# Node stages of a four-layer graph network, two tiles at a time as rows in the accumulator

**Trace summary.** How to read it: one execution, slowest core, us unless ns; L and a number is a source line. 1 busy time by engine, 2 the same in 40 slices (tenths; PEclk the granted TensorE clock), 3 DMA queues, 4 the chain that set the end, 5 groups by cost and what they waited for, 6 DMA issues and landing times. The chain is left out here.

```text
span 9318.5 us, 112711 instructions
## 1 busy us (share of the span) xinstructions
PE 5342.7 (57%) x17403; PEld 3566.6 (38%) x17404; DVE 5992.1 (64%) x11869; ACT 3369.0 (36%) x10505; POOL 5971.7 (64%) x5944
## 2 busy tenths in 40 slices
PE   0023155555576766577756655565757775577772
PEld 0011044444333332344435434444644443444441
DVE  9989344444699999666667744444356665655556
ACT  0001033332344444688852200000168886133331
POOL 4787777775688887677751157775067775177772
PEclk9999977776677777777768777777877776677775
DMA  1011133334100000445550023333045554244544
GB/s 30 1 15 33 51 104 105 105 105 87 37 11 12 11 11 7 123 133 132 132 100 20 28 83 105 104 105 81 24 113 132 132 132 101 79 131 130 130 130 93
DMA packets 396569, 744.27 MB, mean 80 GB/s; under 512 B 136784, under 2 KB 217696, under 8 KB 395808
## 3 DMA queue, kind: packets, MB, share of 16 engines
q0 software_dynamic: 254432, 564.71, 24.3%
q1 hardware_dynamic: 142016, 178.33, 6.8%
HBM read 685.83 MB, written 56.81 MB: 80 GB/s over the span
## 5 line engine op out<-in xcount | busy, mean ns | idle before, releaser
L689 POOL DMA_INDIRECT pass_g<-tab,pass_stage x3328 | 3166.6, 952 | 1187.0 <-issue 1011.6
L710 PE MATMUL pass_agg<-pass_msg,pass_oh 128*128 128x260 f32 (+2 forms) x6656 | 2525.7, 546 | 796.9 <-ACT pass_msg L659 429.1
L760 DVE TENSOR_TENSOR acc<-acc,pass_agg 128x260 f32 (+2 forms) x4160 | 1762.5, 424 | 1561.2 <-PE pass_agg L710 1138.1
L710 PEld LDWEIGHTS pass_agg<-pass_msg,pass_oh 128*128 128x128 f32 x6656 | 1717.6, 274 | 1481.9 <-ACT pass_msg L659 508.0
L659 ACT ACTIVATE pass_msg<-pass_g,pass_msg 128x64 f32<-128x64 f32 (+1 forms) x7488 | 1954.0, 351 | 10.2
L161 POOL DMA_INDIRECT by_dst<-mamba_spay,mamba_sidx x782 | 1014.8, 1298 | 255.3 <-issue 227.9
L199 POOL DMA_INDIRECT by_src<-place_spay,place_sidx x782 | 829.7, 1061 | 310.7 <-issue 237.6
L689 POOL DMA_INDIRECT pass_g<-table,pass_stage x832 | 788.9, 948 | 269.5 <-issue 253.3
L710 PE MATMUL pass_agg<-pass_g,pass_oh 128*128 128x258 f32 x1664 | 611.0, 545 | 480.6 <-DMA pass_g<-tab,pass_stage 427.0
L698 PE MATMUL pass_ed<-pass_edb,pass_ohT 128*128 x2520 | 340.9, 185 | 776.2 <-issue 677.7
L1157 PE MATMUL mamba_pY<-mamba_hC,ident 128*128 128x448 f32 x896 | 540.9, 740 | 353.7 <-DVE mamba_hC L1447 353.5
(11 more groups left out here) (317 smaller groups left out, 6550.2 us busy)
## 6 DMA issues: line engine op xcount, KB each, us to landing
pass_row<-local_rows SPq DMA_DIRECT2D x318, 256.0 KB
pass_g<-tab,pass_stage POOLq DMA_INDIRECT x3328
pass_g<-table,pass_stage POOLq DMA_INDIRECT x832
tab<-node_row SPq DMA_DIRECT2D x14, 910.0 KB, 4.6
by_src<-place_spay,place_sidx POOLq DMA_INDIRECT x782, 2.1
by_dst<-mamba_spay,mamba_sidx POOLq DMA_INDIRECT x782
node_hin<-tab SPq DMA_DIRECT2D x7, 910.0 KB
tab<-node_row SPq DMA_DIRECT2D x7, 899.5 KB, 5.2
```

The lines of the kernel that those rows point to most:

```text
L689: pool.indirect_dma_start(out=g[:, k, j, 0:gw], out_offset=None, in_=table, in_offset=bass.IndirectOffsetOnAxis(ap=stage[:, k, j:j + 1], a ...
L710: pe.matmul(p_agg[j % 4][:, 0:mw], oh[:, k, j, :], msg[:, k % MD, j, 0:mw], start=True, stop=True).then_inc(agg, 1)
L760: dve.tensor_tensor(acc[:, tid, 0:mw], acc[:, tid, 0:mw], p_agg[j % 4][:, 0:mw], ALU.add).then_inc(added, 1)
```

**Starting point.**

- median of 3 runs: 9315.58 us (9315.19 to 9318.26)
- profiled execution, its own time: 9320.21 us
- its span: 9318.5 us
- busy in the span: PE 57%, DVE 64%, ACT 36%, POOL 64%
- DMA: 744.27 MB, mean 80 GB/s

**Task.**

```python
x = layernorm(x + segment_sum(w_e * (x @ W0)[src]) + b)            # layer 0
x = layernorm(x + gat_mamba_ff(x))                                 # layer 1: attention, a scan over sorted nodes, gate, feed-forward
h_neigh = segment_sum(x[src], dst) / max(count, 1)
x = layernorm(x + concat(x, h_neigh) @ W_left + b_left + x @ W_right)   # layer 2
h = relu(layernorm(gat(x, W1, 4 heads) + b1)) ; x = layernorm(x + gat(h, W2, 1 head) + b2)   # layer 3, with own edges for the first 2500 nodes
```

**Patch.** Place: the constants that VectorE reads (the column numbers, the mask, the bias b0) are copied to PSUM, the scratch output of the ranking goes to a byte tile, and x is loaded into xr in two parts, the later tiles first. Node0, node2 and node3: work goes in steps of two tiles (28 steps) with two output buffers; one product, 264 (or 258) columns wide, gives the row and the attention terms; the rows are written into the accumulator and stored from there. Node2: the half of the product that needs only x moves into edge pass 2, two tiles in each turn of its loop. Node3 and node4: the accumulator of the pass starts from the rows that the node stage left in it, times the own-edge weight, in place of zeros, so the table is not loaded back; the gain and shift of node3's norm are applied by ScalarE after the transpose; node4's last scaling moves from VectorE to ScalarE, and its bias is added at the start of pass 3. Lines removed from the rewritten functions are left out here.

```diff
-        keys, junk = (xr[:, :, :].rearrange("p t d -> p (t d)")[:, i * NP:(i + 1) * NP] for i in range(2))
+        keys, junk = xr[:, :, :].rearrange("p t d -> p (t d)")[:, 0:NP], eq[:, :, :].rearrange("p t c -> p (t c)")[:, 0:NP]
+        FREE = -(-NP // D)
...
-        p_tile = [st.ps(f"p_tile{i}", [1, 512]) for i in range(2)]
-        p_deg = st.ps("deg", [P, 512])
+        p_tile = [st.ps(f"p_tile{i}", [P, 512]) for i in range(2)]
+        p_deg = p_tile[1][:, 512 - T:512]
+        p_const = st.ps("const", [P, 512])
+        p_iota, p_before, p_b0 = p_const[:, 0:P], p_const[:, P:2 * P], p_const[:, 2 * P:2 * P + D]
...
+                sp.dma_start(xr[:, FREE:T, :], tiles_of(x)[:, FREE:T, :]).then_inc(xr_got[0], 16)
                 sp.wait_ge(ranked, 1)
-                sp.dma_start(xr[:, :, :], tiles_of(x)).then_inc(xr_got, 16)
+                sp.dma_start(xr[:, 0:FREE, :], tiles_of(x)[:, 0:FREE, :]).then_inc(xr_got[1], 16)
                 sp.wait_ge(x_kept, 16 * NG + 16)
...
+                free(dve.tensor_copy(p_iota, c.iota[:, :]))
+                free(dve.tensor_copy(p_before, c.before[:, :]))
...
+                one = lambda n: p_const[:, 1:2].broadcast_to([P, n])
...
-                    dve.tensor_tensor(ohl[:, k, :, :], bc(c.iota[:, :], 1, SB), bc(e_src.local[:, at], 2, P), ALU.is_equal).then_inc(oh_set, 1)
-                    dve.tensor_tensor(oht[:, k, :, :], bc(c.iota[:, 0:T], 1, SB), bc(tile[:, 0, at], 2, T), ALU.is_equal).then_inc(oh_set, 1)
+                    dve.tensor_tensor(ohl[:, k, :, :], bc(p_iota, 1, SB), bc(e_src.local[:, at], 2, P), ALU.is_equal).then_inc(oh_set, 1)
+                    dve.tensor_tensor(oht[:, k, :, :], bc(p_iota[:, 0:T], 1, SB), bc(tile[:, 0, at], 2, T), ALU.is_equal).then_inc(oh_set, 1)
...
+                dve.wait_ge(w_got, 32)
+                free(dve.tensor_copy(p_b0, b0[:, :]))
...
-                    link(dve.scalar_tensor_tensor(junk2[:, :], keys[:, lo:hi], key[:, t:t + 1], c.before[:, :], ALU.is_equal, ALU.mult,
+                    link(dve.scalar_tensor_tensor(junk2[:, :], keys[:, lo:hi], key[:, t:t + 1], p_before, ALU.is_equal, ALU.mult,
...
-                dve.wait_ge(xr_got, 16)
-                dve.wait_ge(w_got, 32)
-                dve.tensor_tensor(xr[:, :, :], xr[:, :, :], bc(b0[:, :], 1, T), ALU.add).then_inc(xr_set, 1)
-                dve.wait_ge(xr_set, 1)
+                for i, (lo, hi) in enumerate(((FREE, T), (0, FREE))):
+                    dve.wait_ge(xr_got[i], 16)
+                    dve.tensor_tensor(xr[:, lo:hi, :], xr[:, lo:hi, :], bc(p_b0, 1, hi - lo), ALU.add).then_inc(xr_set, 1)
+                dve.wait_ge(xr_set, 2)
...
-def edge_pass(nc, c, name, e, table, acc, heads=0, weighted=False, edtab=None, top=None):
+def edge_pass(nc, c, name, e, table, acc, heads=0, weighted=False, edtab=None, top=None, own=None, bias=None, side=None):
...
-                dve.memset(acc[:, :, 0:mw], 0.0).then_inc(zeroed, 1)
+                if own is None:
+                    dve.memset(acc[:, :, 0:mw], 0.0).then_inc(zeroed, 1)
+                else:
+                    dve.memset(acc[:, :, gw:AW], 0.0).then_inc(zeroed, 1)
+                    own_rows = acc[:, :, 0:D].rearrange("p t (h c) -> p t h c", h=heads)
+                    dve.tensor_copy(acc[:, :, D:gw], own[:, :, :]).then_inc(zeroed, 1)
+                    dve.tensor_tensor(own_rows, own_rows, bc(own[:, :, :], 3, hw), ALU.mult).then_inc(zeroed, 1)
+                if bias is not None:
+                    dve.wait_ge(b_got, 16)
+                    dve.tensor_tensor(bias[0][:, :, :], bias[0][:, :, :], bc(b_row[:, :], 1, T), ALU.add).then_inc(zeroed, 1)
+                if side is not None:
+                    dve.wait_ge(side.got, 48)
+                    dve.tensor_tensor(side.wl[:, :, :], side.wl[:, :, :], side.wr[:, :, :], ALU.add).then_inc(side.summed, 1)
+                    dve.sem_inc(side.added, 1)
+                    dve.sem_inc(side.turned, 1)
                 if heads:
...
+                        if side is not None and k == 3:
+                            side.add(dve, it)
+                for k in range(DEEP):
+                    slot(k, NB - DEEP + k)
+                    if side is not None and k == 3:
+                        side.add(dve, last_it, T % 2)
                 add_sums(NB - 1, tiles_of_batch(nc, e, ENG.DVE, NB - 1))
                 if top is not None:
...
+SUBS = [(g, g * G + lo, min(2, G - lo)) for g in range(NG) for lo in range(0, G, 2)]
+NQ = len(SUBS)
+PER = NQ // NG
+class Product:
+    def __init__(self, c, st, name, turns, out, w):
+        self.c, self.out, self.w = c, out, w
+        self.p_turn = [st.ps(f"{name}_turn{i}", [P, 2, KD, P]) for i in range(turns)]
+        self.xT = [st.sb(f"{name}_xT{i}", [P, KD, 2, P]) for i in range(2)]
+        self.turned, self.moved, self.made, self.taken = (st.sem(f"{name}_{n}") for n in ("turned", "moved", "made", "taken"))
+    def turn(self, pe, q, src):
+        r = len(self.p_turn)
+        if q >= r:
+            pe.wait_ge(self.moved, q - r + 1)
+        _, lo, n = SUBS[q]
+        for i in range(n):
             for k in range(KD):
+                last = pe.transpose(self.p_turn[q % r][:, i, k, :], src[:, lo + i, k * P:(k + 1) * P], self.c.ident[:, :])
+        last.then_inc(self.turned, 1)
+    def move(self, act, q, gain=None, shift=None):
+        n = SUBS[q][2]
+        act.wait_ge(self.turned, q + 1)
+        if q >= 2:
+            act.wait_ge(self.made, q - 1)
+        p = self.p_turn[q % len(self.p_turn)]
+        if gain is None:
+            last = act.activation(self.xT[q % 2][:, :, 0:n, :], p[:, 0:n, :, :].rearrange("p i k n -> p k i n"), ACT.Copy)
+        else:
+            for k in range(KD):
+                last = act.activation(self.xT[q % 2][:, k, 0:n, :], p[:, 0:n, k, :], ACT.Relu, scale=gain[:, k:k + 1], bias=shift[:, k:k + 1])
+        last.then_inc(self.moved, 1)
+    def make(self, pe, q, weight):
+        pe.wait_ge(self.moved, q + 1)
+        if q >= 2:
+            pe.wait_ge(self.taken, q - 1)
+        for i in range(SUBS[q][2]):
+            for k in range(KD):
+                last = pe.matmul(self.out[q % 2][:, i, 0:self.w], self.xT[q % 2][:, k, i, :], weight[:, k, :], start=k == 0, stop=k == KD - 1)
         last.then_inc(self.made, 1)
...
+    def take(self, act, q, rows):
+        _, lo, n = SUBS[q]
+        act.wait_ge(self.made, q + 1)
+        act.activation(rows[:, lo:lo + n, 0:self.w], self.out[q % 2][:, 0:n, 0:self.w], ACT.Copy).then_inc(self.taken, 1)
+def projected_rows(c, st, name, turns, heads):
+    return Product(c, st, name, turns, [st.ps(f"{name}_row{i}", [P, 2, 512]) for i in range(2)], D + 2 * heads)
+def store_rows(sp, st, proj, acc, table, heads, stored):
+    for g in range(NG):
+        at = slice(g * G, (g + 1) * G)
+        sp.wait_ge(proj.taken, (g + 1) * PER)
+        sp.dma_start(tiles_of(table)[:, at, :], acc[:, at, 0:D + heads]).then_inc(stored, 16)
+    sp.wait_ge(stored, 16 * NG)
+def split_rows(link, proj, acc, es, edtab, heads):
+    link.eng.wait_ge(proj.taken, NQ)
+    link(link.eng.tensor_copy(es[:, :, :], acc[:, :, D:D + heads]))
+    link(link.eng.tensor_copy(edtab[:, :, 0:heads], acc[:, :, D + heads:D + 2 * heads]))
...
+                    g = SUBS[q][0]
+                    if q % PER == 1 and g + 1 < NG:
                         grp.root(act, g + 2, var, rooted)
+                    if q % PER == PER - 1:
+                        proj.take(act, q, acc)
+                    if q + 1 < NQ:
+                        proj.move(act, q + 1)
+                    if q % PER != PER - 1:
+                        proj.take(act, q, acc)
             @block.tensor
             def _(pe):
...
+                def turn(q):
+                    if q % PER == 0:
+                        pe.wait_ge(y_set, q // PER + 1)
+                    proj.turn(pe, q, xr)
+                pe.wait_ge(weights, 18)
+                turn(0)
+                for q in range(NQ):
+                    if q % PER != PER - 1:
+                        turn(q + 1)
+                    proj.make(pe, q, wide)
+                    if q % PER == PER - 1 and q + 1 < NQ:
+                        turn(q + 1)
             @block.vector
             def _(dve):
                 dve.memset(grp.eps[:, :], EPS).then_inc(weights, 1)
+                dve.tensor_copy(wide[:, :, D:], wa[:, :, :]).then_inc(weights, 1)
                 link = Chain(dve, chain)
+                for g in range(NG):
                     at = slice(g * G, (g + 1) * G)
+                    link(dve.tensor_tensor(xr[:, at, :], xr[:, at, :], acc[:, at, 0:D], ALU.add))
+                    grp.stats(link, xr[:, at, :], var)
+                    grp.scale(link, g + 1, xr[:, at, :], xr[:, at, :], var, rooted)
                     dve.sem_inc(y_set, 1)
+                split_rows(link, proj, acc, es, edtab, HEADS)
...
+class SageBeside:
+    ROUNDS = T // 2
+    def __init__(self, c, xr, w_left, w_right, b_left):
```

(225 more changed lines are left out.)

249 lines of the change are left out of this document (74 added, 175 removed).

**Forecast.** The path was taken as barrier-ended stages: GpSimd's scatters end place, its gathers bind the passes, TensorE, VectorE and group handovers set node stages. 60 + 45 + 125 + 100 + 65 - 30 = 365 less gave 8950 us, range 8860 to 9060.

**After the run.** Change in run time: -4.5%.

The kernel with the change takes 8895.87 us (median of 4 runs, 8889.0 to 8896.64), beside 9316.92 us for the kernel before on the same chip: ratio 0.9546, 95% interval 0.953 to 0.9561. The profiled execution has a span of 8894.2 us, 424.3 less than before.

What follows compares the result with a forecast made beforehand.

Steps and rivals of the forecast that it cites:

- sum of 365: Whole kernel: 60 + 45 + 125 + 100 + 65 - 30 = 365 us less, from 9315 to 8950 us.
- Node3: forecast 100 less: Node3, 212 us with TensorE busy 102: VectorE loses four of eight whole-group operations, leaving 112 us, so 100 less.
- Node2: forecast 125 less: Node2 loses 58 us of products with x, their transposes and attention products, still awaits each group's norm: 183, 125 less.
- Node0: forecast 45 less: Node0, 151 us: with two-tile steps and the attention product folded in, it comes to 106 us, so 45 less.
- TensorE's 80 us and 26 us of ends: Node0 becomes TensorE's 80 us and ends, 106 us in all.
- Node4: forecast 65 less: Node4, VectorE's alone, 110 us busy: two fused or moved operations stay of six, leaving 68 us, so 65 less.
- Place: forecast 60 less: Place, ended by GpSimd's scatters: constants in PSUM cut three waits from 49 to 28.5 us, 60 us less.
- the earlier load of x gives nothing: Place: the earlier x load lies beside GpSimd's scatters, so it gains nothing.
- Given back: forecast 30: Own-edge products and bias before passes 3 and 4, products inside pass 2: mostly hidden behind GpSimd's gathers, 30 us cost.

**Why the prediction was right, and which of its terms were off.**

The main cause of the 421 us less (8895.87 against 9316.92) is that the engine which does most in each of four node stages has less to do there: TensorE's busy time in node0 and node2 fell by 124 us (316.9 to 192.6), VectorE's in node3 and node4 by 133 (242.9 to 110.2). With less waiting between the engines this makes 393.5 of the 424.3 us between the traces. The placing stage gives another 76.9, because its scatters are no longer held, and passes 2 to 4 take back 45.0. The forecast, 8950 us in a range of 8860 to 9060, named these parts and their signs; its sum of 365 was 56 too small against the measured medians. Runs put back the order of the steps, the separate attention products and part of VectorE's work; none puts back steps of a whole group, or the loading of the table in node3 and node4, by itself.

**Node3: forecast 100 less, measured 121.0 less.** The step was that VectorE loses four of eight whole-group operations. The cause was right and the count one short: the rows show five gone, four of 14.2 us and the ReLU of 7.7. VectorE's busy time in the stage went from 133.4 to 67.5 us, and with the gain, the shift and the ReLU alone put back on VectorE (36 us of work) the stage went from 95 to 141 us. The overlap carries a further part: with TensorE turning each step right before its own product, and the same work, the stage took 120 us.

**Node2: forecast 125 less, measured 121.6 less.** The step was that the stage loses the products with x, their transposes and the separate attention products. These took TensorE 58.5, 13.4 and 23.1 us there, 95 in all; its busy time fell by 81 us (215.4 to 134.8), and the other 41 of the 122 are time in which it waited; no run separated these. Putting the attention terms back as a product of their own made the stage 25.6 us longer. The products with x now lie in pass 2, where GpSimd's gathers set the time: with them left out that pass is 10 us shorter, and a single gather at its start accounts for those 10, so in the turns of the loop they cost nothing that shows.

**Node0: forecast 45 less, measured 71.2 less.** The step was that the stage becomes TensorE's 80 us and 26 us of ends. The ends came to 27, the 80 was mis-sized: TensorE is busy for 57.8 of 84 us. The 80 took its operations at the pace of the trace before, where the granted clock in this stage was 0.69; in the new order it is 0.90, and the same 98 transposes take 15.0 us in place of 22.5. What of this is the clock's was not separated: with a short wait in each step TensorE was busy for 64.7 us at 0.93. Both halves of the new order count: without turning a step ahead the stage took 101 us, with the attention terms as a product of their own 95.

**Node4: forecast 65 less, measured 79.7 less.** The step was that VectorE alone sets this stage and keeps two of six operations. The mechanism was right, the size cautious. VectorE's busy time fell from 109.5 to 42.7 us; with the last scaling alone put back on VectorE the stage took 63.5 us in place of 53.3.

**Place: forecast 60 less, measured 76.9 less.** The step that GpSimd's scatters set the end, and that they are held while VectorE makes one-hot columns from two inputs in SBUF, was right: with nothing but the constants put back into SBUF the stage took 1166.8 us in place of 1090.6, and the wait before a batch went from 28.5 back to 49 us. The forecast overlooked a second operation of the same kind: adding b0 to x, 13.2 us long, during which one scatter lasted 13.80 us in the trace before. The stage's scatters together are 77.3 us shorter, which is the whole gain. That the earlier load of x gives nothing held, within 3.5 us.

**Given back: forecast 30, measured 45.0.** Here the reasoning failed, on a small term. The prediction said that the own-edge products and the bias ahead of passes 3 and 4, and the products inside pass 2, mostly hide behind the gathers. The products inside pass 2 do. The own-edge products and the bias do not, because they hold the gathers themselves: both inputs of these VectorE operations lie in SBUF, and the first gather of pass 3 lasted 13.33 us and the second 12.77, as long as the two operations of 13.2 us each, where a gather takes 0.95. Pass 3 became 23.0 us longer, pass 4, with one such operation, 10.8. With the weights and the bias row copied to PSUM first, the gathers took 1 us again, pass 3 gave back 18.0 us and pass 4 11.6, and the kernel took 8840.27 us, ratio 0.9513 to before. Pass 2 became 11.2 us longer, 10.0 of it one gather that lasted 10.97 us, until 0.8 us after a sum of two weight matrices in SBUF; that this sum holds it is argued from the traces. It was the rule that the prediction had used for the placing stage, left unused in the passes.

The Trainium skill, page "SBUF — State Buffer", section "Who interferes with whom", says that a VectorE instruction with two SBUF inputs contends with a GpSimd instruction that reads SBUF, and that one with at most one SBUF input, outside its 2-port modes, does not. The trace agrees: 13.33 us against 1.00 for the same gather with one input moved to PSUM. The same section infers that an elementwise operation of two tensors leaves the issue of DMAs alone; for these indirect DMAs, whose indices lie in SBUF, the measurement is the other way, and it decides.

**What to carry to other kernels.**

Where GpSimd issues gathers or scatters that set the time, look at every long VectorE operation beside them and ask where its two inputs lie: copying three small constants to PSUM gave 76 us in the placing stage here, and some 30 more were still to be had at the start of two passes. Look also at short operations with two inputs in SBUF that stand behind a long one: a sum of 0.63 us went with a gather of 10.97. In a stage that hands whole groups from engine to engine, see whether work can move to a stage that waits for gathers (58.5 us of products cost nothing that showed there), fold a narrow product into the wide one beside it (8 columns cost 24 us alone), and work one step ahead (18 to 25 us a stage). When summing a new schedule from the rows of an old one, check the granted clock at which those rows were taken.

**What was not expected of the hardware.**

TensorE's granted clock went the other way than expected from gaps. In node0 it was 0.69 before, where TensorE waited for whole groups, and 0.90 after; with a short wait in each of the 28 steps it was 0.93; with VectorE's work back in node3, where TensorE waited 64.5 us for seven groups, it was 0.76 against 0.88. So few long waits went with the lower level, 1.2 GHz, for more of the stage, and many short ones did not. The Trainium skill, page "TensorE: Matmul & The Clock Gate", section "Part 1: The HAM clock gate", has the clock follow how busy the engine has lately been. These rows do not speak against it, but the mean of a stage does not tell the clock: TensorE was busy for 101.5 of 151 us at 0.69 and for 64.7 of 97 us, the same share, at 0.93, and what differed was how its waits lay.

A hold by VectorE looks like one long DMA issue in GpSimd's rows, busy time and not a wait: 13.33 us in a row of 0.95. Of the 48.3 us by which the four passes' gathers grew (3166.6 to 3214.9), the four long ones, 13.33, 12.77, 13.32 and 10.97 us, make 46.6 beyond their usual 0.95 each, and a mean of 966 ns against 952 hides it. The fourth began under a setting to zero, beside which gathers elsewhere took 0.95 us, with the two-input sum still waiting its turn on VectorE: an operation that has not begun can go with a hold.
